# Step sizes, B and C of the later groups made inside the scans: a macaron block with a selective scan

## The edit

- TensorE's preparation makes convolution, turn and z product of all four groups, but B, C and step sizes of group 0 alone. Those of group q + 1 are made in group q's scans: B and C after step 2, step sizes after step 4, into the y bank that is free then (`next_bank`).
- ScalarE, in the scans of group q, for group q + 1: the rounded B and C after step 5, absolute value after step 7, positive part (`Relu`, instead of VectorE's max) after step 8, exponential after step 10, logarithm after step 11. `preload_act_table_set` loads a table that holds both functions.
- B and C are two fp32r parts: the rounded value (ScalarE) and the rest (`bc_lo`, VectorE after step 5). The tile `bc` and the matrix `sel_r` are fp32r; the last 32 of the 96 rows have zeros in the matrix.
- GpSimd adds `delta` after step 11 and multiplies `gate` after step 12 for groups 1 to 3; VectorE does so for group 0, ahead of the scans.
- `y_add` stands after step 2 instead of 3; 12 instead of 9 matmuls in `keep_clock`.

The orders that the program gives to the engines follow. On ScalarE, from the last group's silu to the first decay (L600) before: L558, L559 and L563 are the split and the absolute value, L568 the exponential, L594 the logarithm.

The addition and the product stand behind steps 11 and 12, in each of the first three groups. The diff, cut:

```
-DT_BANK, BC_BANK = (6, 6, 6, 0), (7, 7, 7, 1)
-Y_AFTER = 3
+DT_BANK, BC_BANK = 6, 7
+Y_AFTER = 2
+PE_BC_AT, ACT_HI_AT, DVE_LO_AT, PE_DT_AT = 2, 5, 5, 4
+ACT_ABS_AT, ACT_RELU_AT, ACT_EXP_AT, ACT_LN_AT = 7, 8, 10, 11
+POOL_DELTA_AT, POOL_GATE_AT = 11, 12
...
-        bc = sb("bc", [P, T], BF16)
+        bc = sb("bc", [BCR, T], F32R)
+        soft = hidden[:, 2, :]
...
@@ pool @@
+                def before(q, n):
+                    if n == POOL_DELTA_AT:
+                        pool.wait_ge(log_done, q + 2)
+                    if n == POOL_GATE_AT:
+                        pool.wait_ge(delta_ready, q + 2)
...
                 for n in range(N):
+                    before(0, n)
                     step(n, n, n < 4)
+                    prepare(0, n)
...
@@ act @@
+                def before(q, n):
+                    if n == ACT_HI_AT:
+                        act.wait_ge(bc_made, q + 2)
+                    if n == ACT_ABS_AT:
+                        act.wait_ge(dt_made, q + 2)
+                        act.wait_ge(delta_ready, q + 1)
+                    if n == ACT_EXP_AT:
+                        act.wait_ge(dt_read, q + 2)
+                    if n == ACT_LN_AT:
+                        act.wait_ge(exp_done, q + 2)
+                    if n == N - 1:
+                        act.wait_ge(delta_ready, q + 2)
...
                 for n in range(N):
+                    before(0, n)
                     copy_c(n, n, n < 1, n < 4)
                     decay((n + 1) // N, (n + 1) % N)
+                    prepare(0, n)
...
@@ pe @@
-                keep_clock(9)
+                keep_clock(12)
+                turn_group(1, 0)
+                for q in range(GROUPS):
+                    convolve(q)
+                    if q + 1 < GROUPS:
+                        turn_group(1, q + 1)
+                    through_w_z(q)
+                    if q == 1:
+                        pe.wait_ge(gate_ready, 1)
+                        through_w_bc(0, ps[:, BC_BANK, :])
+                        through_w_dt(0, ps[:, DT_BANK, :])
...
+                def prepare(q, n):
+                    if n == PE_BC_AT:
+                        if isinstance(q, int) and q == 0:
+                            pe.wait_ge(dt_read, 1)
+                        else:
+                            pe.wait_ge(yT_ready, q)
+                        pe.wait_ge(gate_ready, GROUPS)
+                        through_w_bc(q + 1, next_bank(q))
+                    if n == PE_DT_AT:
+                        pe.wait_ge(bc_ready, q + 2)
+                        pe.wait_ge(gate_ready, GROUPS)
+                        through_w_dt(q + 1, next_bank(q))
...
@@ dve @@
+                def bc_lo(q, bank):
+                    dve.wait_ge(bc_hi_done, q + 1)
+                    part = bc[0:2 * N, group_cols(q)]
+                    dve.tensor_tensor(part, bank[0:2 * N], part.bitcast(F32), ALU.subtract).then_inc(bc_ready, 1)
...
                 for n in range(N):
                     if n == N - 1:
-                        dve.wait_ge(dg_ready, DVE_DELTAS)
-                        dve.wait_ge(pool_dg_ready, GROUPS - DVE_DELTAS)
+                        dve.wait_ge(dg_ready, 2)
                     b_times_input((n + 1) // N, (n + 1) % N, n + 1 < 4)
                     scan(0, n, n < 4)
-                    if n + 1 < DVE_DELTAS:
-                        add_delta(n + 1)
-                    if n % 4 == 3 and n // 4 + 1 < DVE_DELTAS:
-                        gate_delta(n // 4 + 1)
+                    prepare(0, n)
```

More of the change, by code:

```diff
@@ L434, in mamba @@
                 for n in range(N):
+                    before(0, n)
                     step(n, n, n < 4)
-                with pool.Fori(1, GROUPS) as q:
+                    prepare(0, n)
+                with pool.Fori(1, GROUPS - 1) as q:
                     for n in range(N):
+                        before(q, n)
                         step(q * N + n, n, False)
+                        prepare(q, n)
+                for n in range(N):
+                    step((GROUPS - 1) * N + n, n, False)
             pool.wait_ge(consts_in_s, 16)
@@ L576, in mamba @@
                     scale_experts(0, g)
[L577 to L594, removed]
+                copy_turned(1, 0)
+                scale_experts(0, 3)
+                copy_turned(1, 1)
+                input_silu(0)
+                input_silu(1)
+                copy_turned(1, 2)
+                act.wait_ge(bc_made, 1)
+                bc_hi(0, ps[:, BC_BANK, :])
+                act.wait_ge(dt_made, 1)
+                dt_abs(0, ps[:, DT_BANK, :])
+                dt_positive(0, ps[:, DT_BANK, :])
+                nc.scalar.preload_act_table_set("natural_log_exp_and_others")
+                act.wait_ge(dt_read, 1)
+                soft_exp(0)
+                act.wait_ge(exp_done, 1)
+                soft_log(0)
+                copy_turned(1, 3)
+                input_silu(2)
+                input_silu(3)
+                nc.scalar.preload_act_table_set("natural_log_exp_and_others")
                 def decay(q, n):
@@ new lines, in mamba @@
+                add_experts(0, 0)
+                input_statistics(0)
+                add_experts(0, 1)
+                normalise(1, 0)
+                input_statistics(1)
+                add_experts(0, 2)
+                normalise(1, 1)
+                input_statistics(2)
+                add_experts(0, 3)
+                normalise(1, 2)
+                gate_product(0)
+                input_statistics(3)
+                normalise(1, 3)
+                gate_product(1)
+                bc_lo(0, ps[:, BC_BANK, :])
@@ new lines, in mamba @@
+                dve.wait_ge(log_done, 1)
+                dve.tensor_tensor(delta[:, 0:GT], delta[:, 0:GT], soft, ALU.add).then_inc(delta_ready, 1)
+                dve.wait_ge(delta_ready, 1)
+                dve.tensor_tensor(gate[:, 0:GT], gate[:, 0:GT], delta[:, 0:GT], ALU.mult).then_inc(dg_ready, 1)
+                gate_product(2)
+                gate_product(3)
+                dve.wait_ge(gate_ready, GROUPS)
+                for bank in range(2):
+                    i = dve.memset(ps[:, DECAY_BANK + bank, 0:GT:L], 0.0)
@@ L1232, in y_add @@
+                i.then_inc(decay_padded, 1)
                 def y_add(q, bank=None):
```

195 lines of the change are left out of this document (80 added, 115 removed).

## What the kernel has to compute

```
xz = x @ W_in.T;  x_in, z = halves
x_conv = causal depthwise convolution of x_in, 4 taps, + b_conv
gate  = silu(x_conv) * z
delta = softplus(gate @ W_dt.T + b_dt)            # the step sizes, (b, l, 128)
B, C  = halves of gate @ W_xproj.T                # 16 numbers of each per row
h[l]  = exp(delta * A) * h[l-1] + delta * gate * B     # for 128 channels x 16 states
y     = sum over the 16 states of h * C, + x
out   = layernorm(y) * gamma + beta, @ W_out.T + b_out
```

## The kernel as it stood

| | us |
|---|---|
| three runs | 493.73, 493.79 (median), 494.57 |
| the profiled execution | 493.7 |
| its span, first to last instruction | 491.8 |
| first expert layer, to about | 151 |
| middle layer: preparation | 151 to 204 |
| middle layer: 64 scan steps | 204 to 317 |
| middle layer: rest, and routing of the next | 317 to 356 |

### Profiler output for the unedited kernel

One profiled execution on the slowest core, in us unless ns is written; L12 is line 12 of the kernel. 1 busy time (PEld: TensorE's weight loads), 2 busy tenths in 40 slices (PEclk: granted clock), 3 DMA queues, 4 the chain that ended last, 5 costly groups with the idle time before them and its releaser, 6 DMA issues.

```text
span 491.8 us, 8827 instructions
## 1 busy us (share of the span) xinstructions
PE 425.4 (86%) x2155; PEld 283.4 (58%) x2156; DVE 310.5 (63%) x810; ACT 254.9 (52%) x575; POOL 267.9 (54%) x249
## 2 busy tenths in 40 slices
PE   8988999999994798599898898866789999999950
PEld 3656888888884243132222222342558888888840
DVE  5783444444443974899999999896634444444425
ACT  3673554554553436856666666455234554554514
POOL 4027777777533240467776777652077766775330
PEclk9887999999999699589999999989699999999995
DMA  8921111111201200000000000002011111112016
GB/s 282 378 87 48 47 47 48 41 45 44 37 22 57 114 2 1 0 1 0 2 0 1 0 0 0 2 0 85 2 40 52 47 47 36 50 44 41 20 29 235
DMA packets 11097, 25.01 MB, mean 51 GB/s; under 512 B 3389, under 2 KB 3396, under 8 KB 11072
## 3 DMA queue, kind: packets, MB, share of 16 engines
q1 hardware_dynamic: 6080, 15.40, 8.7%
q0 software_dynamic: 4992, 9.32, 6.6%
HBM read 17.36 MB, written 8.26 MB: 52 GB/s over the span
## 4 chain that ended last, share of the span: by engine, by line
PE 58%; DVE 18%; issue 8%; ACT 7%; DMA 4%; POOL 3%; ACTq 0%; POOLq 0%; SPq 0%; DVEq 0%
PE ps L809 13%; DVE ring_space L1253 10%; PE ps L780 8%; PE ps L781 8%; PE ps L782 8%; PE ps L800 7%; PE ps L857 3%; ACT shared L608 2%; PE ps L753 2%; PE ps L775 2%; POOL shared L431 2%; DMA ring_space<-expert_rows 2%; ACT ps L600 1%; PE ps L693 1%; PE ps L686 1%
## 5 line engine op out<-in xcount | busy, mean ns | idle before, releaser
L382 POOL DMA_INDIRECT xg<-xn_rows,get_i x78 | 80.4, 1031 | 73.4 <-DVE get_i L1090 43.5
L1135 DVE TENSOR_TENSOR hidden<-ps,hidden 128x256 f32<-128x256 f32 x156 | 59.1, 420 | 91.3 <-ACT hidden L523 81.7
L390 POOL DMA_INDIRECT expert_rows<-ysb,put_i x78 | 78.6, 1008 | 50.7 <-DVE ysb L1143 32.0
L431 POOL TENSOR_TENSOR shared<-ring_space,shared 128x512 f32<-128x512 f32 x64 | 82.7, 1292 | 30.9 <-DVE ring_space L1253 30.4
L523 ACT ACTIVATE hidden<-ps 128x256 f32<-128x256 f32 x156 | 51.5, 382 | 76.6 <-PE ps L782 76.5
L809 PE MATMUL ps<-w_down,hT 128*128 x624 | 82.4, 275 | 0.0
L907 PE MATMUL ps<-shared,consts 128*128 128x512 f32 x128 | 73.0, 653 | 9.8 <-POOL shared L431 6.8
L809 PEld LDWEIGHTS ps<-w_down,hT 128*128 128x128 f32 x624 | 75.8, 192 | 0.1
L780 PE MATMUL ps<-w_hi,xT_hi 128*128 x156 | 69.1, 443 | 0.7 <-issue 0.7
L530 ACT COPY hT<-ps 128x512 f32<-128x512 f32 x78 | 45.6, 585 | 34.1 <-PE ps L800 34.1
L781 PE MATMUL ps<-w_lo,xT_hi 128*128 x156 | 62.6, 401 | 0.0
(11 more groups left out here) (155 smaller groups left out, 607.2 us busy)
## 6 DMA issues: line engine op xcount, KB each, us to landing
w_lo<-in_experts SPq DMA_DIRECT2D x8, 512.0 KB, 8.0
ring_space<-expert_rows SPq DMA_DIRECT2D x6, 512.0 KB, 4.9
xn_rows<-xn SPq DMA_DIRECT2D x8, 256.0 KB, 4.1
w_down<-in_experts SPq DMA_DIRECT2D x1, 2048.0 KB, 12.5
xg<-xn_rows,get_i POOLq DMA_INDIRECT x78, 2.6
expert_rows<-ysb,put_i POOLq DMA_INDIRECT x78, 2.3
x<-in_x_rows SPq DMA_DIRECT2D x4, 256.0 KB, 5.1
gate<-expert_rows SPq DMA_DIRECT2D x2, 512.0 KB, 6.7
```

The lines of the kernel that those rows point to most:

```text
L382: pool.indirect_dma_start(out=xg[:, r, :], out_offset=None, in_=xn_dram[l], in_offset=bass.IndirectOffsetOnAxis(ap=get_i[:, t:t + 1].bitca ...
L390: pool.indirect_dma_start(out=y_dram[l], in_=ysb[:, t % RING, :], in_offset=None, out_offset=bass.IndirectOffsetOnAxis(ap=put_i[:, t:t + 1 ...
L431: pool.tensor_tensor(hc[:, n % 4, :], hs[:, n % 4, :], c_row[:, n % 4, :], ALU.mult).then_inc(hc_ready, 1)
L1135: dve.tensor_tensor(hact[:, slot % 2, half], ps[:, UP_BANK[slot % 2], half], gelu[:, slot % 2, half], ALU.mult).then_inc(hact_done, 1)
```

## Measured

The kernel now needs 1.5% less time.

The changed kernel takes 487.15 us (median of four runs, 486.12 to 487.3) against 494.18 for the kernel before on the same chip (four runs, 493.73 to 495.59). The ratio over the runs is 0.9845, 95% interval 0.9823 to 0.9867; the two medians alone give 0.9858. It is faster, by 7.0 us where 11.4 us were forecast, and its time lies 0.85 us above the range.

What follows compares the result with a forecast made beforehand. VectorE bounds the 64 scans at 1.71 us a step; ahead of them a chain through convolutions and ScalarE does. Terms -12.6 - 2.4 + 2.4 + 1.2 = -11.4 take 493.7 to 482.3 us, range 479.8 to 486.3.

Steps and rivals of the forecast that it cites:

- Start of the scans: Preparation ahead of the scans: with only group 0's step sizes made there, first scan at 191.3 instead of 203.91, gaining 12.6 us.
- Deltas out of VectorE's scans: VectorE in the scans: four additions and products of groups 1 and 2 go, 0.61 each, gaining 2.4 us.
- The subtraction: VectorE after step 5, second part of B and C: 0.6 itself plus 0.2 wait, three times, costing 2.4 us.
- The wait is 0.2: VectorE's subtraction after step 5 waits 0.2 us for ScalarE's rounded copy, ending near 1.28 behind the scan's start.
- GpSimd: Group change: VectorE waits 0.4 us for GpSimd's gate product, three times, costing 1.2; bounds 0 and 1.8 each.
- the lag costs no more: GpSimd after the group change: its late step 13 ends before scan 17 needs the buffer; 0.44 a step pays back.
- ScalarE and TensorE, "Nothing": Inside the scans: ScalarE's five instructions and TensorE's two products per group fit their idle time, costing nothing.
- After the last scan nothing changes: From the last scan to the kernel's end: the time stays as before, a term of 0.
- The signs: Signs of being wrong: first scan after 194, a GpSimd step row far over 1.27, or VectorE waiting for a spread.
- GpSimd's boundary case: Rival at the group change: GpSimd at its slowest rows costs 1.8 us a boundary, 486.5 us in all; chance 0.10.
- The cold clock: Rival in group 0's scans: TensorE stays at 1.2 GHz, steps cost 2.6 us, 499 us in all; chance 0.03.
- the waits at nothing: Rival in the scans: all waits hidden, the ends of the bounds at nothing, 480.7 us; chance 0.05.

Runs made afterwards that it cites:

- run seven: Changed kernel with all waits behind each step's own work, deltas one step earlier, subtraction after scan 6, step-size product after step 5: 483.88 us, 0.9784 of before.
- Run one: Changed kernel with ScalarE's waits for TensorE's B/C and step-size products behind that step's copy and decay: 488.70 us, scans 115.84 against 117.93.
- run five: Changed kernel with six more warming matmuls between TensorE's first spreads, ahead of the first sum: 486.88 us.
- run two: Changed kernel with exponential, logarithm, GpSimd's addition and its product each one step earlier: 484.51 us, scans 117.57.
- run eight: As run seven, with warming matmuls in TensorE's idle time, between the first spreads and in the second routing: 482.0 us, 0.9737 of before.

## Afterwards

### Why the prediction was right and wrong

- *Start of the scans*: right, -12.96 for -12.6. The path was the one named: last silu, load, decay. The last silu started 0.4 earlier behind the first mark than reckoned; TensorE's stretch was right otherwise. Each load cost its row, 1.28, and no idle time stands beside it. The Trainium skill (ScalarE: Activation LUTs, What ACT_TABLE_LOAD costs) adds a drain of 1.38 us to each switch; no row here shows one.
- *Deltas out of VectorE's scans*: right, 2.43 for 2.4.
- *The subtraction*: its own 0.6 was right (run seven). Wrong was "The wait is 0.2": the copy was taken to be "made on ScalarE after step 5's copy and decay" at their old times. It looked at what comes behind the waiting subtraction on VectorE, and not at what stands behind ScalarE's wait for TensorE's product, which is step 5's copy and the decay. That mis-sized the term by 2.8 us (5.2 for 2.4), the largest part of the miss. Run one takes 2.3 of it back (5.2 to 2.9); 0.85 of group 0's share is the clock (run five; the two overlap there).
- *GpSimd*: the mechanism and its order of events were right, the size was not: 2.46 for 1.2. In group 0 it was right, 0.31 for 0.4. In groups 1 and 2 the sum took 0.05 to 0.07 for each hand-over from one instruction to the next that waits for it, and nothing for VectorE's; the rows have 0.24, 0.26 and 0.31. The logarithm also ended 0.1 later than reckoned (1.51 for 1.40 behind scan 11), since ScalarE's wait for its own exponential stood ahead of a copy (0.18). The step's claim that "the lag costs no more" held only because the gate wait covered it; run two laid it bare, through TensorE's queue.
- *ScalarE and TensorE, "Nothing"*: of their busy time that was right. Their waits were taken for nothing as well: that ScalarE's wait for TensorE's product holds ScalarE's own copy and decay is in no term. This is the step that failed.
- *After the last scan nothing changes*: true of the code, but the stretch came out +2.4, most of it by the clock. -1.3 ahead of the block hides half of that.
- *The whole miss*, 4.8 us: the subtraction 2.8, the group change 1.3, the stretches outside the block 1.1 (+2.4 and -1.3), and the start -0.4. Without the 1.1, which nobody forecast, the time would have come just inside the range with the two terms as wrong as they are.
- *The signs*: none of the three that it named for being wrong came (first scan at 189.65, GpSimd's steps at 1.27 to 1.28, and the spread that the trace names was not what VectorE waited for). What told was the size of its own waits: 0.83 for ScalarE's copy and 0.99 at the group change, for 0.2 and 0.4.
- *The rivals*: GpSimd's boundary case (486.5) came nearest in time but for another reason: the larger part was ScalarE's queue, for which no rival stood. The cold clock lasted 3 us, not all of group 0. Its 499 also counts 20 steps, where a group has 16, which would give 495.6; and with the waits at nothing the prediction's own terms give 480.5, not 480.7. Neither bears on the miss.

### What to carry to other kernels

When work is tucked into another stage's idle time, size its waits, not its durations: for each wait write down the instruction that it stands ahead of, since an in-order queue holds that one too. Put such a wait behind the step's own work; here that, together with shifts by one step, took 5.2 of 117.9 us away (run seven). And follow a lag on through the next queue: GpSimd 4 us behind its scan became TensorE late with a spread, and only then VectorE waited.

### What the hardware showed

- With TensorE idle for 0.3 to 0.9 us between its first spreads, its clock fell to 1.2 GHz for 3 us (granted clock 0.50 from 193 to 195), though it had been at 2.4 GHz for the 20 us before and TensorE busy for 27.56 of the 29 us from 161 to 190. Six warming matmuls of about 0.2 us in those gaps held it (run five).
- The clock can fall inside the scans as well: in run eight a sum took 2.07 us at 245.50 instead of 1.02, and VectorE waited 0.51 for the spread behind it.
- The same hand-over between two instructions took 0.04 to 0.08 us in group 0 and 0.24 to 0.31 in groups 1 and 2, in both runs of the changed kernel (at the group change). The cause was not tried.
- VectorE's addition of 128x512 took 1.12 us (182.29, L1272) where others took 0.65 to 0.69; GpSimd's addition over x (178.33 to 182.86) ran beside its first half. That the two are connected was not tried.
